# Latent attention: context keys and values of three tiles made ahead, in a new order on four engines

## The diff under test

For tiles 0 to 2 the context is turned, scaled and split into high and low parts during the experts' blocks. Its keys and values are made as units of 128 context rows by 512 columns, and the latents' keys and values likewise, so that a tile has two units of each instead of four mixed ones. The units of context keys and values 0 to 3 are made between the experts and the first step, units 4 and 5 in the steps of groups 1 and 3. The results lie where the experts' weights were. The keys' and queries' turns into the one bank get an order worked out from a list. The latent attention's preparation on VectorE (gain, mask, bias) moves into the experts' blocks, and the products that nothing reads before the first step go from 40 to 18. In the ternary feed-forward the up product of the last two tiles has a bank of its own, and the last tile is rounded on VectorE instead of GpSimd. The buffer of scores stays one. The diff, cut to its core:

```diff
+    HOISTED = 3
+    EARLY_UNITS = 4
+    CONTEXT_UNITS = 2 * HOISTED
...
+    def kinds(g):
+        if g >= 4 * HOISTED:
+            return [QUERIES, KEYS] if g % 2 == 0 else [KEYS]
+        if g % 2 == 0:
+            return [QUERIES, LATENT_KEYS]
+        return [CONTEXT_KEYS] if early_unit(g) < CONTEXT_UNITS else []
+    def early_unit(g):
+        return EARLY_UNITS + g // 2
+    def slot_of(kind, g):
+        return 0 if kind == QUERIES else 1 + g % 2
+    UNITS = [(CONTEXT_KEYS, -1 - p) for p in range(EARLY_UNITS)] + [(kind, g) for g in range(G) for kind in kinds(g)]
+    PLACE = [(2, 0, 1, 2)[n] if n < EARLY_UNITS else slot_of(*UNITS[n]) for n in range(len(UNITS))]
+    LAST_THERE = [max((k for k in range(n) if PLACE[k] == PLACE[n]), default=None) for n in range(len(UNITS))]
+    KEY_TURN = {n: k for k, n in enumerate(n for n, (kind, g) in enumerate(UNITS) if kind != QUERIES)}
...
+    def turn_context(pe, t, step):
+        pe.wait_ge(context_normed, t + 1)
+        pe.wait_ge(moe.xT_copied, step)
+        pe.transpose(ps_c, ctx_rows[:, t, :], c.ident[:]).then_inc(context_turned, 1)
+    def gain_context(act, t, step):
+        if t == 0:
+            act.wait_ge(w_in, LOADED)
+        act.wait_ge(context_turned, t + 1)
+        act.wait_ge(moe.x_turned, step + 1)
+        if t >= 2:
+            act.wait_ge(c_l_done, t - 1)
+        act.activation(cT[:, t % 2, 0:2, :].rearrange("p q n -> p (q n)"), ps_c, ACT.Identity, bias=columns[:, 2:3],
+                       scale=columns[:, 0:1]).then_inc(context_gained, 1)
+        act.activation(cT[:, t % 2, 2, :], ps_c[:, 0:S], ACT.Identity, bias=columns[:, 2:3],
+                       scale=columns[:, 0:1]).then_inc(context_gained, 1)
+    def high_context(act, t):
+        act.wait_ge(context_gained, 2 * (t + 1))
+        act.copy(c_h[:, t], cT[:, t % 2]).then_inc(c_h_done, 1)
+    def low_context(pool, t):
+        pool.wait_ge(c_h_done, t + 1)
+        pool.tensor_tensor(c_l[:, t], cT[:, t % 2], c_h[:, t], ALU.subtract).then_inc(c_l_done, 1)
...
     def gpsimd_start(pool):
         pool.wait_ge(slots_done, 1)
-        pool.wait_ge(experts_out, 16 * NB)
-        for t in range(FETCH):
-            fetch(pool, t)
+        inverse_norm(pool, 0)
+        pool.wait_ge(moe.y_stored, 16 * NB)
+        fetch(pool, 0)
+        fetch(pool, 1)
+        inverse_norm(pool, 1)
...
     def gpsimd(pool, s):
         if live(s, 0, G) and s % 4 == 0 and s != 4:
             inverse_deviation(pool, s // 4)
+        if s == 0:
+            inverse_norm(pool, 2)
+            inverse_norm(pool, 3)
         if live(s, 2, G) and (s - 2) % 4 == 0:
             t, b = (s - 2) // 4, ((s - 2) // 4) % 2
+            places = slice(1, 3) if t < HOISTED else slice(0, 4)
             pool.wait_ge(z_h_done, t + 1)
-            pool.tensor_tensor(z_l[:, b], zT[:, b], z_h[:, b], ALU.subtract).then_inc(z_l_done, 1)
+            pool.tensor_tensor(z_l[:, b, places], zT[:, b, places], z_h[:, b, places], ALU.subtract).then_inc(z_l_done, 1)
         if live(s, 3, G):
 
-            for keys, n in products(s - 3):
-                b = n % 3
-                pool.wait_ge(reduced, n + 1)
-                pool.tensor_tensor(rnorm[:, b], square_sums[:, b], c.half_pow[:, 0:8], ALU.pow).then_inc(rnorm_done, 1)
+            for kind, n in products(s - 3):
+                inverse_norm(pool, n)
...
+    def place_context_keys(act, p, count):
+        act.wait_ge(k_turned, count)
+        if p == 0:
+            act.wait_ge(moe.down_made, NB)
+        act.copy(kT_first[:, p // 2, 4 * (p % 2):4 * (p % 2) + 4, 1:3, :],
+                 ps_t[:].rearrange("p (c q n) -> p c q n", c=4, q=2)).then_inc(kT_copied, 1)
...
+    def upper_context_values(act, p, src):
+        act.wait_ge(v_made, p + 1)
+        act.copy(v_first[0:S, p // 2, 1, HALF * (p % 2):HALF * (p % 2) + HALF], src[0:S, :]).then_inc(v_copied, 1)
+    def lower_context_values(eng, p, src, copied):
+        eng.wait_ge(v_made, p + 1)
+        cols = slice(HALF * (p % 2), HALF * (p % 2) + HALF)
+        copy = eng.copy if copied is v_copied else eng.tensor_copy
+        copy(v_first[S:P, p // 2, 0, cols], src[S:P, :]).then_inc(copied, 1)
+    def scalar_first(act):
+        square(act, 0)
+        square(act, 1)
+        act.wait_ge(moe.down_made, NB)
+        upper_context_values(act, 0, ps_early_values[0])
+        square(act, 2)
+        upper_context_values(act, 1, ps_early_values[1])
+        place_context_keys(act, 0, 1)
+        square(act, 3)
+        upper_context_values(act, 2, ps_early_values[0])
+        upper_context_values(act, 3, ps_early_values[1])
...
+        if s == 3:
+            for p in range(1, EARLY_UNITS):
+                place_context_keys(act, p, p + 1)
+        if late_values(s) is not None:
+            upper_context_values(act, late_values(s), ps_vp)
+            lower_context_values(act, late_values(s), ps_vp, v_copied)
...
+    def vector_first(dve):
+        sum_squares(dve, 0)
+        sum_squares(dve, 1)
+        dve.wait_ge(moe.down_made, NB)
+        lower_context_values(dve, 0, ps_early_values[0], v_lower_copied)
+        normalise(dve, 0)
+        sum_squares(dve, 2)
+        lower_context_values(dve, 1, ps_early_values[1], v_lower_copied)
+        sum_squares(dve, 3)
+        lower_context_values(dve, 2, ps_early_values[0], v_lower_copied)
...
@@ vector(dve, s)
+            normalise(dve, 1)
+            lower_context_values(dve, 3, ps_early_values[1], v_lower_copied)
+        if s in (2, 3):
+            normalise(dve, s)
...
+    def context_keys(pe, p, out):
+        first = W_KV + HALF * (p % 2)
+        three(pe, out[:], context_rows_of(c_h, p, 0), context_rows_of(c_l, p, 0),
+              slice(first, first + HALF)).then_inc(kq_made, 1)
+    def context_values(pe, p, out):
+        first = W_KV + INNER + HALF * (p % 2)
+        three(pe, out[:], context_rows_of(c_h, p, 1), context_rows_of(c_l, p, 1),
+              slice(first, first + HALF)).then_inc(v_made, 1)
+    def tensor_first(pe):
+        pe.wait_ge(moe.hid_done, NB)
+        pe.wait_ge(c_l_done, HOISTED)
+        context_keys(pe, 0, ps_early_keys[0])
+        context_keys(pe, 1, ps_early_keys[1])
+        context_values(pe, 0, ps_early_values[0])
+        context_keys(pe, 2, ps_early_keys[2])
+        pe.wait_ge(moe.y_copied, NB)
+        context_values(pe, 1, ps_early_values[1])
+        turn(pe, 0, k_turned)
+        pe.wait_ge(kq_normed, 1)
+        context_keys(pe, 3, ps_early_keys[3])
+        pe.wait_ge(v_copied, 1)
+        pe.wait_ge(v_lower_copied, 1)
+        context_values(pe, 2, ps_early_values[0])
+        pe.wait_ge(v_copied, 2)
+        pe.wait_ge(v_lower_copied, 2)
+        context_values(pe, 3, ps_early_values[1])
+    def turn_early_keys(pe):
+        pe.wait_ge(zT_done, latents_done(0))
+        for n in range(1, EARLY_UNITS):
+            pe.wait_ge(kT_copied, n)
+            turn(pe, n, k_turned)
...
@@ queries_and_keys(pe, s)
+                if kind == QUERIES:
+                    if g == 0:
+                        pe.wait_ge(v_copied, EARLY_UNITS)
+                        pe.wait_ge(v_lower_copied, EARLY_UNITS)
+                    first = W_Q + half * HALF
+                    three(pe, out[:], latents_of(z_h, t), latents_of(z_l, t), slice(first, first + HALF)).then_inc(kq_made, 1)
...
@@ ternary
+        return banks[2] if lag == UP and t >= NT - 2 else banks[t == NT - 1]
...
+            if t == NT - 1:
+                dve.wait_ge(size_steps, 4 * (t + 1))
+                dve.wait_ge(xq_done, t)
+                dve.tensor_scalar(xr[:, b], z[:, b, :], scale[:, b], ROUND, ALU.mult, ALU.add).then_inc(xr_done, 1)
+                dve.wait_ge(xr_done, t + 1)
+                dve.wait_ge(x_turned, t - 1)
+                dve.tensor_scalar(xq[:, b], xr[:, b], ROUND, LEVELS, ALU.subtract, ALU.min).then_inc(xq_done, 1)
...
-        BUSY_FIRST, BUSY = 40, {2: 9, 39: 3, 40: 4, 41: 8, 43: 4, 45: 4, 47: 6, 49: 2}
-        HIGH_AT, LOW_AT, SHARES_AT, WEIGHTS_AT, CONTEXT_AT = 2, 4, 7, 8, 17
+                         attn.context_rstd_done, w_h, w_l, share, slot, routed.slots_done, sorted_y, moe)
+        tern = ternary(Mem(nc, ctx, "ternary_"), banks[1], (banks[6], banks[0], banks[1]), c, a, xres, perc, out)
+        BUSY_FIRST, BUSY = 18, {2: 9, 39: 3, 40: 4, 41: 8, 43: 4, 45: 4, 47: 6, 49: 2}
+        HIGH_AT, LOW_AT, SHARES_AT, WEIGHTS_AT, CONTEXT_AT = 2, 4, 7, 8, 12
+        TURN_AT, HIGH_CONTEXT_AT, GAINS_AT = 14, 15, 18
...
@@ block.tensor
+                if live(s, TURN_AT, perc.hoisted):
+                    perc.gain_context(act, s - TURN_AT, s)
...
+                if s == GAINS_AT:
+                    perc.prepare_gain(dve)
+                if s == GAINS_AT + 1:
+                    perc.prepare_mask(dve)
+                if s == GAINS_AT + 2:
+                    perc.prepare_bias(dve)
+            perc.vector_first(dve)
...
-            pe.wait_ge(moe.hid_done, NB)
```

(89 more changed lines are left out.)

232 lines of the change are left out of this document (135 added, 97 removed).

## The program it belongs to

```python
x = x + tanh(g_xattn[0]) * cross_attention(layernorm(x), ctx)          # 16 heads of 8
x = x + tanh(g_ffn[0]) * mixture_of_experts(layernorm(x))              # 8 experts, top 2
x = x + tanh(g_xattn[1]) * latent_attention(ctx, layernorm(x), mask)   # 16 heads of 64
x = x + tanh(g_ffn[1]) * ternary_ffn(x)

def latent_attention(x, latents, mask):     # here x is the context
    xn, ln = layernorm(x), layernorm(latents)
    q = ln @ Wq                             # 128 -> 1024
    k, v = split(concatenate([xn @ Wkv, ln @ Wkv]))
    sim = rmsnorm(q) * scale @ rmsnorm(k).T           # per head, masked
    return softmax(sim) @ v @ Wout + bout
```

## Baseline

| what | value |
|---|---|
| median of 3 runs | 373.02 us (370.98 to 388.96) |
| the profiled execution | 371.45 us; span of its slowest core 369.6 us |
| TensorE, VectorE, ScalarE, GpSimd busy | 84%, 75%, 67%, 54% of the span |
| experts' last product copied out | 149.3 us |
| first gathered rows added | 157.0 us |
| first scores of the latent attention | 175.7 us |
| mean granted clock of TensorE | 0.94 |

### Profiler output for the unedited kernel

The page is one execution under the profiler, slowest core; times in us unless marked ns, Lnnn a source line. Parts: engine busy times, 40 slices in busy tenths (PEclk is TensorE's granted clock), DMA queues, the critical chain, the costliest instruction groups (busy, mean ns, idle before and its releaser), DMA issues.

```text
span 369.6 us, 9614 instructions; the slowest of 8 cores (367.1 to 369.6 us)
## 1 busy us (share of the span) xinstructions
PE 309.9 (84%) x3370; PEld 222.9 (60%) x3370; DVE 277.5 (75%) x698; ACT 246.7 (67%) x662; POOL 200.7 (54%) x237
## 2 busy tenths in 40 slices
PE   7879986217999998957889999999999999987873
PEld 3457765103777776524667677777877777765631
DVE  4567985796897777345587878889999997966663
ACT  2578986433756666034789897979989898886232
POOL 5697987134463410367747576786856575512130
PEclk9989999556999999996899999999999999999996
DMA  7613233575222351110000000000000000000000
GB/s 158 205 55 95 70 106 108 166 198 108 44 52 59 47 41 30 30 28 0 17 2 16 2 8 10 2 18 2 16 3 9 3 9 3 9 2 8 3 7 22
DMA packets 12514, 16.35 MB, mean 44 GB/s; under 512 B 1986, under 2 KB 9540, under 8 KB 12468
## 3 DMA queue, kind: packets, MB, share of 16 engines
q1 hardware_dynamic: 10004, 12.66, 11.9%
q0 software_dynamic: 1248, 2.56, 5.0%
q10 hardware_dynamic: 1216, 0.53, 0.5%
HBM read 13.19 MB, written 2.56 MB: 43 GB/s over the span
## 4 chain that ended last, share of the span: by engine, by line
PE 42%; DVE 20%; ACT 12%; issue 11%; POOL 5%; DMA 3%; ACTq 0%; DVEq 0%; POOLq 0%
ACT probs L1216 5%; PE bank L939 4%; PE bank L940 4%; PE bank L941 4%; DVE perceiver_square_sums L1293 4%; PE bank L1369 3%; DVE perceiver_qk_n L1285 3%; PE bank L967 3%; DVE perceiver_neg_peak L1256 2%; PE bank L1434 2%; PE bank L1480 2%; DMA experts_rows_blk<-z_out,row_of 2%; PE bank L1502 2%; PE bank L1423 2%; PE bank L1357 2%
## 5 line engine op out<-in xcount | busy, mean ns | idle before, releaser
L1172 POOL TENSOR_TENSOR perceiver_rnorm<-perceiver_square_sums,half_pow 128x8 f32<-128x8 f32 x48 | 81.6, 1708 | 18.8 <-DVE perceiver_square_sums L1293 18.5
L1216 ACT ACTIVATE probs<-bank,perceiver_neg_peak 128x128 f32<-128x128 f32 x128 | 45.2, 367 | 4.1 <-DVE perceiver_neg_peak L1256 3.9
L1293 DVE TENSOR_REDUCE perceiver_square_sums<-perceiver_squares 128x8 f32<-128x512 f32 x48 | 31.6, 681 | 16.8 <-ACT perceiver_squares L1183 16.7
L919 POOL DMA_INDIRECT experts_rows_blk<-z_out,row_of x23 | 22.9, 995 | 38.5 <-PE bank L949 25.1
L1357 PE MATMUL bank<-w_h,perceiver_z_h 128*128 128x256 bf16 (+1 forms) x144 | 42.0, 291 | 1.6 <-DVE oT L1264 1.3
L1359 PE MATMUL bank<-w_h,perceiver_z_l 128*128 128x256 bf16 (+1 forms) x144 | 41.8, 290 | 0.0
L1358 PE MATMUL bank<-w_l,perceiver_z_h 128*128 128x256 bf16 (+1 forms) x144 | 41.8, 290 | 0.0
L1285 DVE SCALAR_TENSOR_TENSOR perceiver_qk_n<-perceiver_rnorm,bank 128x512 f32<-128x512 f32 x48 | 32.1, 682 | 5.2 <-POOL perceiver_rnorm L1172 5.2
L1183 ACT ACTIVATE perceiver_squares<-bank 128x512 f32<-128x512 f32 x48 | 27.9, 619 | 3.7 <-PE bank L1359 3.4
L1151 POOL DMA_INDIRECT perceiver_expert_y<-sorted_y,slot x16 | 15.8, 985 | 25.3 <-DMA sorted_y<-experts_rows_blk 21.9
L1216 ACT ACTIVATION_READ_ACCUMULATOR probs<-bank,perceiver_neg_peak 128x1 f32 x128 | 26.3, 205 | 0.0
(11 more groups left out here) (268 smaller groups left out, 907.6 us busy)
## 6 DMA issues: line engine op xcount, KB each, us to landing
attention_raw<-split_w SPq DMA_DIRECT2D x16, 480.0 KB, 4.1
sorted_y<-experts_rows_blk SPq DMA_DIRECT2D x23, 64.0 KB
ternary_raw<-tern_w SPq DMA_DIRECT2D x1, 768.0 KB, 7.2
z_out<-z_rows SPq DMA_DIRECT2D x8, 64.0 KB, 1.9
perceiver_w_out<-perc_out SPq DMA_DIRECT2D x1, 512.0 KB
out<-xres SPq DMA_DIRECT2D x8, 64.0 KB, 1.6
experts_rows_blk<-z_out,row_of POOLq DMA_INDIRECT x23, 3.7
ctx_rows<-ctx ACTq DMA_DIRECT2D x1, 320.0 KB, 6.0
```

Source lines behind the costliest of these rows:

```text
L1172: pool.tensor_tensor(rnorm[:, b], square_sums[:, b], c.half_pow[:, 0:8], ALU.pow).then_inc(rnorm_done, 1)
L1216: act.activation(probs[:, b, u], scores[:, u // 2, u % 2, :], ACT.Exp, bias=neg_peak[:, b, u:u + 1], accum_out=sums[:, b, u:u + 1]).then_i ...
L1293: dve.reduce_sum(square_sums[:, b], squares[:, b].rearrange("p (h d) -> p h d", d=D1), AX.X).then_inc(reduced, 1)
```

## Forecast, written ahead of the run

The prediction took TensorE, ScalarE and VectorE as nearly full, so lost work prices a step. Its terms, -4.8 + 1 + 2.5 + 0.3 - 1.5 = -2.5 us, gave about 370.5 us; predicted 370 us, range 362 to 377.

## On the chip

The edit cost 2.0% of the run time.

The changed kernel takes 379.60 us (median of 4 runs, 378.85 to 379.99), before 372.45 us (4 runs). Medians here take in all runs, while ratios leave out those in which the cores of one die or of both ran at a lower clock, here one run of before at 388.96 us; without it the median before is 371.89 us, 7.7 us less than after. The ratio is 1.0203 with a 95% interval of 1.0163 to 1.0243: slower, by about 2%.

The account below looks back on a forecast made before the run.

Parts of the forecast that it names:

- Three engines are nearly full, so a step is priced by the work that it loses.: Steps of tiles 0 to 2: ScalarE gains least, 0.6 us a step in eight of twelve steps, 4.8 us off.
- In the other two pairs ScalarE has 1 us more.: First two pairs of steps: ScalarE keeps its squares, gets four half copies of values for two; 1 us more.
- a way to a slower kernel: Pause before attention: early keys, powers and copies move first scores by 8 us, not 2.5; 381 us; slower 0.11.
- The start is 2.5 us later.: Pause between experts and attention: powers on GpSimd and early keys' turns delay the first scores by 2.5 us.
- Preparation moved into the experts adds 0.3 us.: Experts' blocks: the preparation moved into them adds about 0.3 us.
- The last tile's rounding and an own bank give 1.5 us.: Last tile: rounding on VectorE and an own bank for the up product take about 1.5 us off.

## Afterwards

### Why the prediction was wrong

I forecast 370 us (362 to 377), 2.5 us less than before; the kernel takes 379.60 us, 7.7 us more than the 371.89 us before (the median of the three runs that count in the ratio), outside the range and on the other side. **The main cause: the change made three serial stretches longer, and where it freed most work a serial loop, hardly shorter than the step before, keeps the pace, not an engine's load.** The experts take 1.55 us longer, the start of the latent attention 2.51 us, its first four steps 1.68 us, and the eight steps behind them nearly as long as before (40.30 us instead of 40.61), with less work in them. A step here runs from one "peak", the reduce that gives the maxima of a group's scores, to the next; there are 32, and the first 13 belong to tiles 0 to 2 and the first group of tile 3. These are means over the eight cores of one traced execution each. With products that nothing reads in TensorE's new gaps the clock stayed full in the steps on seven of eight cores and the kernel took 377.32 us, 1.04% above the kernel before instead of 2.03%. The 1% that is left (3.9 us) is about the 4.1 us of experts and start.

- **"Three engines are nearly full, so a step is priced by the work that it loses."** This step failed: the price of a step was wrong. I took 4.8 us off eight steps at 0.6 us of ScalarE's work each. The work did go: on core 0 ScalarE was busy 47.78 us from the first to the 13th peak instead of 51.94, 2.8 of these 4.2 us less in the last eight steps. The time did not: those eight steps became 0.3 us shorter, and 0.7 us on cores that had full clock there (39.63 against 40.34). Before the change TensorE was busy 37.88 of these 40.34 us, so its load may have set the pace then; with 32.62 of 39.63 us it does not now. That all three engines are 94 to 99% busy late in the stage, with the ternary feed-forward woven in, says nothing of the steps of tiles 0 to 2, and an order that is full under one load is not full under another. In the changed kernel the pair of steps is a serial loop: peak, exponentials, two half copies of values, turn of probabilities, scores, peak, and in the other step TensorE's products ahead of the scores. With one half copy shortened by 0.42 us a pair took 9.17 us instead of 9.58, in three of four pairs: that work is in the loop. Moving the squares, key copies, sums and products away brought the 0.7 us and no more. The change also has two copies of 0.58 us where each pair had two of 0.59, so in the one place that a run showed to count it removed nothing and bunched both behind the same four exponentials.
- **"In the other two pairs ScalarE has 1 us more."** The first four steps took 1.68 us more. The size is near, the reason mostly wrong: on core 0 ScalarE was busy 15.36 us in them instead of 16.75, because most of the work on the two late context units (those made in the first two pairs of steps), their four half copies of values included, comes ahead of the first peak. Without the late units these steps were 0.9 us shorter, with TensorE's gaps filled 1.9 us. The half clock was the larger part: at full clock the four steps take 19.5 us (gaps filled), and before the change 19.1 and 19.2 us on the two cores with full clock there. I had it only as a way to a slower kernel, and at the start. On core 3 the clock was 0.55 from 170 to 180 us before the change, mostly ahead of the first peak; after it, it is 0.83 in each of the three 10 us from 190 to 220 us, in the loop.
- **"The start is 2.5 us later."** Measured 2.51 us; the size is right. The cause I gave, GpSimd's powers ahead of what the first scores need, is right at most in part: with GpSimd's order changed, so that the first two tiles' deviations and the low part of the latents come ahead of those powers, the start took 30.7 us instead of 30.3. Without the late context units it took 28.6 us in the mean, and 27.9 to 28.0 us on the three cores that kept full clock there. That puts 1.7 to 2.3 us on the late units, which I had charged to the steps. The rest I did not separate.
- **"Preparation moved into the experts adds 0.3 us."** The experts took 1.55 us more. From the tenth to the 19th block's copy it took 24.35 us instead of 22.62 (medians), at 2.51 us a block before. One took 3.10 us: ScalarE's work on a context tile waited 0.74 us for GpSimd, and the block's gate stood behind it. One took 3.0 to 3.4 us, for a reason I did not find, and one 3.07 to 3.14 us, with the mask rows (1.39 us) on VectorE ahead of its product. The term was undersized five times: the engines' average slack was there, but not between two given instructions. No run was made with either part left out, so how the 1.55 us divides between context and preparation stays open.
- **"The last tile's rounding and an own bank give 1.5 us."** They give nothing: from the last output of latent attention to the last addition 16.86 us against 16.63. With the ternary feed-forward's last two tiles put back as before the change, the kernel took 379.69 us. The remaining 1.0 us of the stretch behind the last peak comes from single cores: half clock on the output product (15.4 us instead of 13.83 on two cores) and the last stores. Neither appears on all cores, and the other kernels with the new tail took 32.9 to 33.8 us there instead of 34.0.

The clock's part, told by the rows: between 185 and 214 us each core of the changed kernel has 6.8 to 10.3 us at 1.2 GHz instead of 2.4. On every core the clock first falls during, or within 0.6 us behind, the one wait of 3.1 us. After the later waits of 1.5 us for ScalarE's copies, one in each pair of steps, it fell twice on core 3 and never on core 0, where they were as long. The Trainium skill (TensorE: Matmul & The Clock Gate, "A second HAM failure mode: psum-queue depth-cycling") tells of a kernel whose TensorE "micro-idles between MM groups frequently enough" for the clock to swing between its two levels. By that rule the steps with a 1.5 us wait in every pair should swing; the trace agrees in part: the clock is 0.83 in three stretches of 10 us on core 3, but 1.00 from 200 to 220 us on core 0 with the same waits. With the gaps filled it is 1.00 in these steps on seven of eight cores. Core 3, then core 0 of the changed kernel (us, busy time and count of TensorE's matmuls and weight loads, VectorE, ScalarE and GpSimd, clock, DMA share, GB/s):

```profile
190.00:200.00 10.00, 8.23 (x96) 5.35 (x94) 5.93 (x13) 7.28 (x25) 4.32 (x3) 0.83 0.01 2
200.00:210.00 10.00, 8.39 (x97) 5.44 (x97) 6.16 (x13) 7.11 (x25) 5.31 (x6) 0.83 0.05 13
210.00:220.00 10.00, 8.30 (x98) 5.62 (x99) 6.58 (x17) 6.17 (x21) 3.32 (x4) 0.83 0.01 2
...
200.00:210.00 10.00, 7.19 (x101) 4.68 (x100) 7.66 (x18) 7.64 (x27) 5.93 (x5) 1.00 0.05 15
210.00:220.00 10.00, 7.76 (x104) 5.13 (x104) 6.81 (x16) 8.65 (x32) 5.15 (x4) 1.00 0.01 3
```

### What to carry to other kernels

Before work is moved out of a software pipeline, write down the loop of one step (who releases whom, and what stands ahead in each in-order queue) and ask whether the work is in it; high busy shares of several engines do not say so. Shorten one suspected member by a known amount: if the step shrinks by that amount, it is in the loop. Work taken off TensorE left gaps here, and half clock behind them cost 1.9 us in four steps; count that against the gain. Compare stretch by stretch on all cores: the time up to the first block, which no edit touched, moved by 1.9 us between the traced executions (means of 92.9 to 94.8 us).

### What the hardware showed that I had not expected

- A copy of 64 x 512 from a bank takes ScalarE 0.58 us, as much as one of 128 x 512 (0.59 us), and 64 x 8 still 0.16 us. Splitting this copy in two by partitions doubled its price.
- VectorE takes 1.39 us for two mask rows of 1 x 1024 each. One row on one partition costs as much as a reduce over 128 x 512 (0.68 us).
- The half clock falls in different windows on different cores, in the same execution and the same kernel: the step from the sixth to the seventh peak took 4.75 us on core 0 and 5.70 us on core 3.
